# Masks built from 64-row halves with masked units in pairs, and a new order of the feed phases

**Trace summary.** One profiled execution on the slowest core, in us unless ns is written; L12 is line 12 of the kernel. 1 busy time (PEld: TensorE's weight loads), 2 busy tenths in 40 slices (PEclk: granted clock), 3 DMA queues, 4 the chain that ended last, 5 costly groups with the idle time before them and its releaser, 6 DMA issues.

```text
span 454.0 us, 15150 instructions; the slowest of 8 cores (448.4 to 454.0 us)
## 1 busy us (share of the span) xinstructions
PE 409.9 (90%) x5912; PEld 325.8 (72%) x5912; DVE 267.0 (59%) x928; ACT 210.7 (46%) x522; POOL 83.9 (18%) x164
## 2 busy tenths in 40 slices
PE   7889999778889998989989999999999789999896
PEld 6667677677766776789988996666678656666685
DVE  6688887646788778534234236565563454665741
ACT  6345554343545544266555654334343423335335
POOL 5232221212222211000002011012120311211200
PEclk9899999899899999999999999999798988999999
DMA  4544445006534445000001011102110021122100
GB/s 97 118 118 108 101 101 172 1 3 141 120 86 100 100 104 151 2 1 1 3 0 37 7 31 35 38 14 59 38 37 3 12 59 37 42 52 51 38 1 25
DMA packets 61633, 25.48 MB, mean 56 GB/s; under 512 B 50555, under 2 KB 57212, under 8 KB 61564
## 3 DMA queue, kind: packets, MB, share of 16 engines
q1 hardware_dynamic: 60732, 24.26, 22.8%
q10 hardware_dynamic: 832, 0.26, 0.3%
HBM read 10.08 MB, written 0.26 MB: 23 GB/s over the span
## 4 chain that ended last, share of the span: by engine, by line
issue 63%; PE 16%; POOL 12%; DMA 2%; ACT 2%; DVE 2%; SPq 1%; ACTq 0%; POOLq 0%; DVEq 0%
POOL RSTD L454 4%; POOL PARTS L465 4%; POOL XB L460 3%; PE T L1156 2%; PE OB L1182 2%; PE S L1144 2%; PE MB L1192 1%; DMA W<-weights 1%; PE T L1161 1%; DMA QKS<-PARTS 1%; PE OB L1215 1%; PE S L1125 1%; SPq L307 1%; PE A L1103 1%; PE T L1125 1%
## 5 line engine op out<-in xcount | busy, mean ns | idle before, releaser
L595 DVE TENSOR_REDUCE NEGM<-S 128x4 f32<-128x308 f32 (+1 forms) x144 | 80.4, 575 | 9.4 <-PE S L1144 9.0
L454 POOL TENSOR_TENSOR RSTD<-VE,NHALF 128x1 f32<-128x1 f32 x55 | 30.2, 550 | 182.1 <-DVE VE L540 182.1
L920 ACT ACTIVATE PT<-T 128x512 f32<-128x512 f32 x72 | 41.9, 596 | 45.9 <-PE T L1161 45.4
L920 ACT ACTIVATE PTC<-T 77x512 f32<-77x512 f32 x72 | 40.6, 591 | 48.7 <-PE T L1161 47.7
L602 DVE RECIPROCAL REC<-OB 128x128 f32<-128x128 f32 x36 | 34.5, 957 | 40.4 <-PE OB L1182 40.3
L1156 PE MATMUL T<-QKS 64*128 64x128 bf16 (+1 forms) x576 | 54.6, 223 | 2.9 <-ACT PTC L920 2.0
L465 POOL TENSOR_TENSOR PARTS<-QK,PARTS 128x256 bf16<-128x256 f32 x36 | 24.2, 671 | 171.7 <-ACT PARTS L957 171.7
L1161 PE MATMUL T<-MT,PICK 64*128 64x128 bf16 (+1 forms) x576 | 52.7, 219 | 0.0
L1144 PE MATMUL S<-QKS 64*128 64x128 bf16 (+1 forms) x576 | 47.0, 214 | 3.2 <-DVE NEGM L595 1.7
L1156 PEld LDWEIGHTS T<-QKS 64*128 64x128 bf16 (+1 forms) x576 | 35.5, 104 | 17.2 <-issue 8.8
L1144 PEld LDWEIGHTS S<-QKS 64*128 64x128 bf16 x576 | 27.0, 97 | 24.3 <-issue 14.9
(11 more groups left out here) (147 smaller groups left out, 691.2 us busy)
## 6 DMA issues: line engine op xcount, KB each, us to landing
QKS<-PARTS SPq DMA_DIRECT2D x212, 64.0 KB, 2.1
W<-weights SPq DMA_DIRECT2D x31, 256.0 KB, 3.5
X<-x SPq DMA_DIRECT2D x1, 320.0 KB, 3.8
ROW<-rows SPq DMA_DIRECT2D x1, 320.0 KB, 3.1
TILE<-tiles SPq DMA_DIRECT2D x1, 320.0 KB, 2.9
QKS<-PARTS ACTq DMA_DIRECT2D x4, 64.0 KB, 2.3
ROW<-rows SPq DMA_DIRECT2D x1, 256.0 KB, 3.1
out<-X SPq DMA_DIRECT2D x4, 64.0 KB, 1.8
```

What stands on the lines that cost most here:

```text
L454: nc.gpsimd.tensor_tensor(RSTD[:, p:p + 1], VE[:, p:p + 1], NHALF[:, :], ALU.pow).then_inc(sem["x_rstd"], 1)
L595: nc.vector.tensor_reduce(NEGM[:, it.n % 2, u % 2, u // 2:HH:2], S_BANK[u % 2][:, 0:4 * it.keys].rearrange("p (h k) -> p h k", h=4), AX.X, ...
L920: nc.scalar.activation(probs(it)[0:it.keys, 4 * u:4 * u + 4, :].rearrange("p h s -> p (h s)"), T_BANK[u % 2][0:it.keys, :], ACT.Exp, scale ...
```

**Old kernel.**

| quantity | before |
|---|---|
| median time | 455.5 us |
| the profiled execution's own time | 456.07 us |
| its span, slowest core (all: 448.4 to 454.0) | 454.0 us |
| mean granted TensorE clock, core 0 | 0.965 |
| busy TensorE / VectorE / ScalarE / GpSimd | 409.9 / 267.0 / 210.7 / 83.9 us |
| TensorE matmuls | 5912 |
| row maxima on VectorE, 144 instructions | 80.4 us, mean 575 ns |
| masks, 32 in natural order and 32 turned | 379 to 613 ns each |

**Reference program.**

```python
# layer 2 (the third)
block_repr = k.reshape(B, nb, BLOCK, D).mean(axis=2)          # BLOCK = 64, nb = 2
r = jax.nn.relu(block_repr @ r_w1.T + r_b1) @ r_w2.T + r_b2
keep0 = jax.nn.sigmoid(r[0, :, 0]) > 0.5
allowed = keep0[:, None] & keep0[None, :]
scores = jnp.where(allowed_pos[None, None], scores, NEG)
scores = jnp.where(causal[None, None], -jnp.inf, scores)
# layer 3 (the fourth)
scores = jnp.where(mask, scores, -jnp.inf)                    # tril
# layer 0, feed
lin, gelu = jnp.split(x @ Wff1 + bff1, 2, axis=-1)
h = lin * (gelu * jax.nn.sigmoid(1.702 * gelu))
return h @ Wff2 + bff2
# layer 1, feed
eo = jnp.einsum('enf,edf->end', h1, fc2_w) + fc2_b[:, None, :]
mixed = (gathered * gates_f[..., None]).sum(axis=1)
```

**Modification.** Masks are no longer one product over 128 rows and 512 columns. Small constants are made on VectorE (`mask_constants`): block edges of 64 rows (`EDGE`) and generators (`GEN`). The mask of a pair of units is four products of 64 rows and 256 columns, in turn in the lower and upper half of the rows and into the two banks. Units of masked items go two by two: the scores, and the turned scores with their picks, alternate between the two halves, and each pair waits for both reads of the pair before it. In the feed phases the gate product of the next item is issued ahead, the tables of ScalarE are loaded at the end of the attention item before, the expert biases are added first in their step, and parts of the expert items move one expert later. The constants are now made at the first expert item.

```diff
@@
-            def mask(it, bank, turned):
-                m = (2 if it.layer == 2 else 0) + turned
-                nc.tensor.matmul(bank[:, :].rearrange("p (h k) -> p h k", h=4), IDENT_B[:, :],
-                                 MASK[:, m, :].unsqueeze(1).to_broadcast([S, 4, S]), start=True, stop=False, skip_group_check=True)
+            def masks(it, banks, turned):
+                for c in range(2):
+                    for a in range(2):
+                        rows_, g = slice(HALF * a, HALF * (a + 1)), 2 * turned + c
+                        nc.tensor.matmul(banks[a][:, :].rearrange("p (h k) -> p h k", h=4)[:, :, HALF * c:HALF * (c + 1)],
+                                         GEN[rows_, it.layer - 2, g, :],
+                                         EDGE[rows_, it.layer - 2, g, :].unsqueeze(1).to_broadcast([HALF, 4, HALF]),
+                                         start=c == 0, stop=False, skip_group_check=True)
@@ in scores
-                        pe.wait_ge(sem["mask_steps"], 14)
+                        pe.wait_ge(sem["mask_steps"], MASK_STEPS)
+                if it.masked:
+                    if u % 2 == 0:
+                        masked_scores(it, u)
+                    return
@@
+            def masked_scores(it, u):
+                wait(pe, *at("max_read", it.n, u))
+                masks(it, S_BANK, False)
+                for i in range(4):
+                    for a in range(2):
+                        last = nc.tensor.matmul(S_BANK[a][:, i * S:(i + 1) * S], stack_of(it, u + a, i, 0, S),
+                                                stack_of(it, u + a, i, 1, S), start=False, stop=True, skip_group_check=True)
+                        if i == 3:
+                            last.then_inc(sem["s_psum"], 1)
@@
+            def masked_turned_scores(it, u):
+                wait(pe, *at("exp_done", it.n, u))
+                masks(it, T_BANK, True)
+                for i in range(4):
+                    for a in range(2):
+                        nc.tensor.matmul(T_BANK[a][:, i * S:(i + 1) * S], stack_of(it, u + a, i, 1, S),
+                                         stack_of(it, u + a, i, 0, S), start=False, stop=False, skip_group_check=True)
+                if u == 0:
+                    wait(pe, *all_to("mT_ready", it.n))
+                for i in range(4):
+                    for a in range(2):
+                        last = nc.tensor.matmul(T_BANK[a][:, i * S:(i + 1) * S], PICK[HALF * a:HALF * (a + 1), 2 * i + u // 2, :],
+                                                MT[HALF * a:HALF * (a + 1), it.n % 2, :], start=False, stop=True, skip_group_check=True)
...
@@ VectorE: mask_constants, made at the first expert item, and the same for the third layer in block_mask
+            def edges_and_generators(layer, by, ready):
+                for g in range(4):
+                    own = HALF * (g % 2)
+                    nc.vector.tensor_scalar(EDGE[:, layer, g, :], BLOCK[:, g // 2, :], by[:, 4 + g:5 + g], None, ALU.add) \
+                        .then_inc(sem[ready], 1)
+                    nc.vector.tensor_scalar(GEN[:, layer, g, own:own + HALF], BLOCK[:, 2, :], by[:, g:g + 1], None, ALU.mult) \
+                        .then_inc(sem[ready], 1)
+                    nc.vector.tensor_copy(GEN[:, layer, g, HALF - own:128 - own], WHOLE[:, layer, g:g + 1].to_broadcast([128, HALF])) \
+                        .then_inc(sem[ready], 1)
...
@@ VectorE, each step
                 if n == MASKS_AT:
-                    dve.wait_ge(sem["tiles_loaded"], 48)
-                    nc.vector.tensor_copy(MASK[:, 0, :], tile("causal")).then_inc(sem["consts_copied"], 1)
-                    nc.vector.tensor_copy(MASK[:, 1, :], tile("causalT")).then_inc(sem["consts_copied"], 1)
-
+                    mask_constants()
+
+                if kind_is(cur, "moe"):
+                    add_expert_biases(cur)
@@ ScalarE, each step
                 if kind_is(cur, "moe"):
-                    for e in range(3):
+                    for e in range(4):
                         hidden(cur, e)
...
                 if kind_is(cur, "moe"):
-                    for e in range(3, 5):
-                        hidden(cur, e)
-                if new and new.att:
+                    hidden(cur, 4)
+                if new and new.att and not kind_is(cur, "moe"):
                     first_parts(new)
-                    if not kind_is(cur, "moe"):
-                        mid_parts(new)
+                    mid_parts(new)
+                if cur and cur.att and nxt and nxt.feed and nxt.layer != 2:
+                    feed_table(nxt)
                 if kind_is(cur, "moe"):
-                    for e in range(5, E):
+                    hidden(cur, 5)
+                    if new and new.att:
+                        first_parts(new)
+                    for e in range(6, E):
                         hidden(cur, e)
@@ TensorE
+            def start_geglu(it):
+                start_feed(it)
+
+                wait(pe, *all_to("gate_done", it.n - 1))
+                wait(pe, *all_to("hid_done", it.n - 2))
+                fc1(it, T_BANK[0], F, "gate_psum")
@@ TensorE, attention step
+                    if cur.masked and nxt and nxt.att:
+                        turn_maxima(nxt)
                     if n > 0:
                         turned_scores(cur, 2)
...
                     if nxt and nxt.att:
-                        turn_maxima(nxt)
+                        if not cur.masked:
+                            turn_maxima(nxt)
@@ TensorE, feed steps
-                if kind_is(cur, "geglu"):
-                    start_feed(cur)
-
-                    wait(pe, *all_to("hid_done", n - 1))
-                    fc1(cur, T_BANK[0], F, "gate_psum")
+                if kind_is(cur, "geglu") and not kind_is(old, "geglu"):
+                    start_geglu(cur)
...
                         if e == 2:
+                            project_v(prev)
+                        if e == 3:
                             if kind_is(item(n + 3), "guide"):
                                 block_router(n)
-                            project_v(prev)
                             turn_x(new)
-                        if e == 4:
+                        if e == 5:
                             project(new)
...
                     if kind_is(cur, "geglu"):
+                        wait(pe, *all_to("hid_done", n - 1))
                         fc1(cur, T_BANK[1], 0, "fc1_psum")
...
+                    if kind_is(cur, "geglu") and kind_is(nxt, "geglu"):
+                        start_geglu(nxt)
                     turn_x(new)
-                    project(new, True)
+                    project(new, not (kind_is(cur, "geglu") and kind_is(nxt, "geglu")))
```

More of the change, by code:

```diff
@@ L20 @@
 E = 8
+MASK_STEPS = 24
 EPS = 1e-5
@@ L140 @@
         "c_eps", "c_rstd", "c_normed", "c_psum", "cn_psum", "c_ready", "cn_ready", "mask_steps", "mask_psum", "mask_relu",
-        "mask_neg", "mask_exp", "stored", "biases_loaded", "m_cleared", "pick_steps", "zero_set")
+        "mask_neg", "mask_exp", "stored", "biases_loaded", "m_cleared", "pick_steps", "zero_set", "mask_consts", "edges_set")
 def count(name, n, more=0):
@@ L169, in xattn_kernel @@
         IDENT_B = sb("IDENT_B", [128, 128], BF16)
-        MASK = sb("MASK", [128, 4, 128], BF16)
+        EDGE = sb("EDGE", [128, 2, 4, HALF], BF16)
+        GEN = sb("GEN", [128, 2, 4, 128], BF16)
+        BLOCK = sb("BLOCK", [128, 3, HALF])
+        ENDS = sb("ENDS", [128, 2])
+        INNER = sb("INNER", [128, 2])
+        SCALE = sb("SCALE", [128, 8])
+        FIXED = sb("FIXED", [128, 8])
+        GIVEN = sb("GIVEN", [128, 8])
+        WHOLE = sb("WHOLE", [128, 2, 4])
+        NOT = sb("NOT", [128, 3])
         NHALF = sb("NHALF", [128, 1])
@@ L231, in xattn_kernel @@
         RL = sb("RL", [128, 7, 2])
-        KQ = sb("KQ", [128, 1])
         S_BANK = [psum("S0"), psum("S1")]
@@ L289, in att_w, with units_done @@
             return W[:, at0:at0 + D]
+        def units_done(it, u):
+            return 2 * (u // 2) + 2 if it.masked else u + 1
         def half_w(it, k, a):
@@ L318, in xattn_kernel @@
         OPENING = ITEMS[0:4]
-        MASKS_AT = next(it.n for it in ITEMS if it.feed)
-        CONTEXT_AT = MASKS_AT - 2
+        FIRST_FEED = next(it.n for it in ITEMS if it.feed)
+        MASKS_AT = next(it.n for it in ITEMS if it.kind == "moe")
+        CONTEXT_AT = FIRST_FEED - 2
         def x_bank(it):
@@ L593, in row_max @@
                 wait(dve, *all_to("m_parts", it.n - 2))
-                wait(dve, *at("s_psum", it.n, u + 1))
+                wait(dve, *at("s_psum", it.n, units_done(it, u)))
                 nc.vector.tensor_reduce(NEGM[:, it.n % 2, u % 2, u // 2:HH:2],
@@ L724, in routes @@
                 if early:
-                    if kind_is(item(n), "moe"):
-                        add_expert_biases(item(n))
                     if kind_is(item(n + 3), "moe"):
@@ L735, in _, with step, done @@
             mask_steps = [0]
```

(77 more changed lines are left out.)

**Estimate beforehand.** The prediction took TensorE, busy for 90% of the span, to bound the kernel. Net 13 us from the masked items, plus 4 for the feed, minus 1 for constants, gave 16 us off 455.5 us: 440 us, range 430 to 450 us.

**Effect.** The kernel now needs 1.3% less time.

The kernel takes 450.73 us (median of 5 runs) against 456.77 us for the kernel before in the same series: a ratio of 0.9871, interval 0.9835 to 0.9906. It is faster by 1.3%, or 6.0 us, where 16 us were forecast; 450.73 us lies outside the range of 430 to 450 us. Ratios here leave out runs in which one die's clock was held down for long, which the medians of a few runs do not, so ratios are used for every comparison.

The account below looks back on a forecast made before the run.

Parts of the forecast that it names:

- the halves of 64 rows work at the same time: Masked self-attention: a pair's masks need about 0.32 us instead of 0.64 us; 32 pairs give 10 us.
- scores and picks lose a third: Masked items: one half loads while the other multiplies, a mean of 0.3 us per pair, another 9 us over 32 pairs.
- the new waits give back 0.8 us an item: Masked items: the second pair waits for both exponentials and row maxima of the first; 8 items lose 6 us.
- the mask constants cost 1 us: In front of the first expert item: some 40 small VectorE instructions cost about 1 us.
- the feed order brings 4 us: Feed phases: the next gate product ahead, expert biases first and tables loaded early should give 4 us.
- The rival that the halves do not work together (460 us): Masked items: masks stream the same columns, only load gaps are saved, new waits outweigh them: 460 us; slower had chance 0.06.
- the waits for two exponentials at a time outweigh the gain: Masked items, in the slower case: new waits of up to 1.2 us per item, 8 items, 10 us, exceed the saved load gaps.

**Why the prediction was wrong.**

**The main cause.** The change in the masked items brought almost nothing to the time; the new order of the feed phases brought as much alone as the whole change. The feed order alone takes 0.985 of before (0.9801 to 0.9899, median 450.51 us), the full change 0.9871 (0.9835 to 0.9906, 450.73 us), and the masks alone 0.995 (0.9884 to 1.0017). What the masks saved was given back by pairs and by a block of constants: with units one by one, same half masks, the kernel took 0.9775; with the constants also spread between the mixes of the first expert item, 0.9724. A lower granted clock, dealt with at the end of this section, stands beside these two.

**That the halves of 64 rows work at the same time: right, and larger than said.** The prediction took a pair's masks from 0.64 to 0.32 us; they take 0.23 us. It let scores and picks lose a third; the eight scores of a pair went from 0.48 us turned and 0.64 us in natural order to 0.22 and 0.31 us. By these distances TensorE is freed of 27 us over 32 pairs, not 19 us. The Trainium skill, TensorEngine Tiling (Array Packing), section Key Properties, says that different tiles can load weights and multiply in parallel; the trace agrees, with 1,024 columns of masks in 0.23 us, where four scores, 512 columns in one half, took 0.24 us before.

**That the new waits give back 0.8 us an item: this step failed.** A masked item saves TensorE 3.4 us, but the steady steps of the third layer went from 8.41 and 8.45 us to 8.02 and 8.06 us, and six steps together from 53.1 to 48.5 us: 4.6 us out of 20 us. So 2.6 us a step were given back in the mean, not 0.8 us. The prediction counted a wait as the time of one or two instructions on the other engine, laid over an unchanged order (and took a reduction at 0.575 us, the page's mean over two shapes; those of the masked items last 0.68 us). In its place stood a different bound: with both banks given over at once, TensorE and ScalarE work by turns, pair, two exponentials (1.08 us), pair, two exponentials, so that the part from the first turned mask to the projection takes 4.59 us, although the two pairs hold TensorE for only 1.5 us of it. Halving the exponentials of masked items took a steady step from 8.02 to 7.15 us; units one by one, with TensorE needing 1.23 us instead of 0.77 us for two turned units, took it to 7.59 us. In the fourth layer the pair in natural order waits for both row maxima of the pair before (0.75 us of idle time in one step), which holds back the output product behind it. The Trainium skill, TensorEngine Tiling (Array Packing), section PSUM Bottleneck, warns that tiling speeds up TensorE and not the emptying of its banks; the trace agrees, with exponentials of 594 ns each after and 596 ns before.

**That the mask constants cost 1 us: mis-sized.** They are 30 instructions, and VectorE needs 3.8 us for them in one block, in front of the addition that TensorE's second product of the first expert waits for, 3.0 us idle. Spread between the mixes, the stretch from the last attention ahead of the experts to the first behind them went from 101.1 to 99.1 us and the time from 0.9871 to 0.9795 of before. One microsecond of the idle time moved on to other waits.

**That the feed order brings 4 us: right in sign, too small, and from another place.** Alone it brought 1.5%, 6.9 us (4.6 to 9.1). The prediction read it from the 5.3 us of waits in the first feed. These fell to 2.2 us, but waits for the scaled input (`XT`) and for issue of 4.2 us came beside them, and on cores at the same clock (0.97) the stretch around the first feed took 40.9 us before and 40.6 us after. The gain lies in the experts, 103.1 to 99.1 us on all eight cores: the table loaded ahead (a wait of 1.7 us fell to 0.4 us), the biases first (0.8 us gone), and block router and projection one expert later (0.8 us gone). Where the rest of the 6.9 us lies was not found; the interval leaves room for there being none.

**The rival that the halves do not work together (460 us)** did not occur. Its other half, that the waits for two exponentials at a time outweigh the gain, came true in good part: they and the waits for maxima took 2.6 of 3.4 us a step.

**What stays open: the clock.** TensorE's clock is granted at one of two levels, 2.4 or 1.2 GHz, 1.00 and 0.50 in the profile (core 2 after, 198 to 203 us: 0.50). Its mean over the eight cores fell from 0.974 to 0.957. In the stretch from 316 to 345 us every core after the change has some time at the lower level, before only two of eight. Core 2 before and core 1 after:

```profile
316.00:345.00 29.00, 26.17 (x514) 20.41 (x515) 17.05 (x62) 13.41 (x29) 5.21 (x10) 1.00 0.14 30
```

```profile
316.00:345.00 29.00, 26.96 (x421) 21.11 (x425) 15.30 (x58) 11.67 (x24) 5.21 (x10) 0.82 0.13 29
```

Behind the stretch and its length stand busy time and count of TensorE, its weight loads, VectorE, ScalarE and GpSimd, then the granted clock, 1.00 and 0.82; in the same 29 us, 514 matmuls were issued at one and 421 at the other (the stretch holds partly other work; before the change, core 0 at 0.82 issued 458). The cross-attention step right behind the masked ones takes 7.5 us at 1.00, but 9.5 to 9.7 us on six of eight cores after the change (core 0: a clock of 0.65 from 317.6 to 327.3 us), against two before. So over the seven attention steps of the third layer the mean of the cores fell only from 54.1 to 53.2 us, though the masked steps alone save 2.6 us. And from the last attention ahead of the experts to the first behind them four cores, the slowest of all among them, took 102.8 to 104.0 us, where the others took 101.1 to 101.2 us at 1.00. Before the change, core 0 took 56.9 us for the attention of the third layer at a clock of 0.91, and core 2 53.2 us at 1.00. An estimate from these two cores: half-speed time costs about 0.36 us per us (3.7 us for 10 us of it), and some 15 us more of it (twice the 0.017 between the two means, over 450 us) cost 5 us. That the idle time before it brought this on was not tested: no run changed the clock alone. With the feed order alone five cores of eight have time at the lower level in that stretch, and the mean clock is 0.969; with units one by one and the constants spread it is 0.959.

**What to carry to other kernels.**

When a change frees the bounding engine, look for the next loop of hand-overs at the new speed before counting the freed time: two banks given over together make producer and consumer take turns, while one at a time keeps them side by side, and neighbouring units in different row halves overlap by themselves. Small constant work is not free where it stands as a block in an in-order engine's queue; put it where that engine waits anyway. Price each part of a joint change alone: here one part was worth the whole gain, and the other gave back what it saved.

**What the runs showed of the hardware.**

A product of 128 rows between products of 64 rows costs more than its columns. Before the change four score products of 64 rows held TensorE for 0.24 us when picks of 64 rows follow, and 0.32 us when a product over 128 rows follows; after the change eight picks of 64 rows hold it for 0.32 us before such a product (304.62 to 304.94), where eight scores ahead of picks take 0.22 us (304.40 to 304.62 in the trace after). So each such turn costs some 0.1 us, and the old masks made two a unit. The Trainium skill, TensorEngine Tiling (Array Packing), section Key Properties, states that changing the tiling mode drains TensorE; the trace agrees, with 0.08 to 0.1 us.

Weaving by hand was not needed for two halves to overlap: with units one by one, a unit's mask in one half started 0.01 us after the first pick of the unit before it in the other half. The trace before the change shows the same wherever no mask of 128 rows stands between two units, as in the cross-attention (core 6):

```profile
321.88 0.41 PE L1156 MATMUL T<-QKS 64*77 64x128 bf16 x4
322.13 0.22 PE L1161 MATMUL T<-MT,PICK 64*77 64x128 bf16 x1
322.14 0.25 PE L1156 MATMUL T<-QKS 64*77 64x128 bf16 x1
322.71 0.44 PE L1121 MATMUL A<-W,CXT 128*77 128x128 f32 x2
```

The second unit's first score starts 0.01 us after the first unit's first pick, and two turned units take 0.83 us (321.88 to 322.71), where four groups one after another at 0.24 and 0.31 us would take 1.10 us. So that the halves work at the same time could be read before the change, and the 128-row mask between two units is what kept them apart.
